# Early cast, halved transposes and a late eighth input group in a fused convolution, attention and FFN kernel

## The chip, the cores and the metric

The kernel runs on one core of a Trainium2 chip, alone. The metric is the device time in microseconds of one execution; several are made, and the median counts. The core has five engines with programs of their own, which meet through semaphores: the PE (TensorE, matrix products and transposes), VectorE (DVE), ScalarE (ACT), GpSimd (POOL) and SyncE (SP, which only issues transfers). SP, ACT and POOL can issue transfers; these run on 16 DMA engines.

## What is computed

An image batch x (16 samples of 32 x 32 pixels, 48 channels) passes 18 layers of a switch unit, then attention without softmax, then a feed-forward part in an 8-bit float format. Cut to what matters:

```
def switch(x, W1, ln_b, W2, b2, rs):              # x: (B, L, 48), four tokens are one row
    h = x.reshape(B, L // 4, 192)
    f = h @ W1                                    # 192 -> 384
    f = f - mean(f, axis=1) + ln_b                # over the rows of a sample
    f = f * rsqrt(mean(f * f, axis=1) + 1e-3)
    return sigmoid(rs) * h + CAND_W * (gelu(f) @ W2 + b2)

seq = x[:, z_order]                               # then, for 2 blocks: 4 units with a rotation
...                                               # of the order, 4 with the one back, 1 without
t = seq[:, inverse_order]
n = layernorm(t)                                  # over 48 channels
t = t + attention(n)                              # y = (q k^T / sqrt(8)) v for 6 heads, no softmax
n = layernorm(t)
h = relu(q_acc(q_acc(q_mul(n) @ q_mul(W1).T) + q_mul(b1)))      # q_mul: float8 e5m2, q_acc: float16
t = t + q_acc(q_acc(q_mul(h) @ q_mul(W2).T) + q_mul(b2))
```

## The kernel before

**Input.** `tok` holds the 16 samples, two transfers each, which SP and ACT issue (`load_x`, L223; samples 1, 3, 5, 7 by ACT, the others by SP). POOL issues the first unit's weights and then five loads of parameters, whose pieces are of 4 bytes each (`load_units` and the lines behind it, L510 to L523), and, when all of x is in, the weights of the other units. Two samples are a group. The PE turns each of the 8 groups with a permutation matrix (L590) into a bank pair of the tile `hidden`, groups in turns into slot 0 and 1; ACT copies the one bank to `xa`, VectorE the other to `xb` (`turned_in`, L284 and L388). Between these copies ACT and VectorE split the first weights and the first two steps' inputs into a high and a low part, and behind them they work on the parameters (`params`).

**Convolution.** 144 steps, one for each layer and group. A step's `first_product` (L594) is 15 matmuls of 512 columns into `hidden`; VectorE takes moments of it (`moment`, L457), POOL raises the variance to the power -1/2 (L528, `scale`), VectorE makes `shift`, ACT applies gelu (L335) and makes the high part g_h (L345), VectorE the low part g_l (L478). `second_product` (L618) is 15 matmuls into `switched`, and VectorE adds the kept part and writes the result. The PE's program is the first product of step n, then the second of step n - 1.

**Attention and FFN.** A pipeline of 17 turns. In turn i sample i is normalised (`NORM_1`), sample i - 1 goes through attention (`ATTEND`), i - 2 through the second norm (`NORM_2`), i - 3 through the first FFN product (`EXPAND`), i - 4 through the second (`REDUCE`). Each engine has the order of a turn's work written out by hand. The names that matter:

- PE: `small` with gram (L1166), `norm_ps` (L1175), the product with gram (L1183), which waits for ACT's copy of gram; `turn_next` (L1138), four transposes of the next sample into `turned_ps` (L1073, L1074); the second norm turned (L1125), `small` with the heads (L1205), the sums `y_ps` (L1135), the FFN's `h_ps` (L1119) around `mixed` (L1228).
- ACT: copy of `y_ps` (L907), `h` from `h_ps` (L891, two for each half) and one rectified half (L898), copies of gram, norm_t, spread_v (L919 to L926), the next sample (L882) and the second norm (L903).
- VectorE: `add_bias` (L971, h_b), `quantise` (L981, the cast h_q to 8 bits, which needs ACT's rectified half too), the moments of both norms (L948) and their spread (L953), `centre` (L957), gmat (L1021), y_b (L988), the first norm (L1033) and the sum with `mixed` (L1038).
- POOL, in this order: rstd of the first norm (L825), centred (L840), rstd of the second (L825), the second norm in 8 bits (L847, norm_8; the profile calls it norm), the result o (L832).

On VectorE a turn begins with the second half of a sample's FFN (`add_bias`), goes on with the moments of both norms, then the cast of that second half:

```
            if t.has(REDUCE):
                add_bias(t.i - REDUCE, t.slot(REDUCE), 1)
            ...
            if t.has(REDUCE):
                quantise(t.i - REDUCE, t.slot(REDUCE), 1)
```

Of the kernel before, what the change touches and what calls it, by code (L numbers as in the profile page):

```python
# [24 lines left out]
P = 128  # L25
BATCH, SIDE, CH = 16, 32, 48
# [3 lines left out]
PB = U4 - P  # L30
# [127 lines left out]
def convolution(nc, ctx, early, psum, x, w1, ln_bias, w2, b2, res_scale, perm, xa, xb, raw1a, prefetch):  # L158
# [59 lines left out]
    x_in = [sem(f"s_x_in{g}") for g in range(GROUPS)]  # L218
    raw_in = [sem(f"s_raw_in{i}") for i in range(2)]

    by_scalar = (1, 3, 5, 7)

    def load_x(queue, b):  # L223

        src = x[b].rearrange("(R r) (C c) h -> r R C (c h)", r=2, c=2)
        for r in range(2):
            queue.dma_start(tok[:, b, :, r, :], src[r]).then_inc(x_in[b // 2], 16)
# [3 lines left out]
    def sync(sp):  # L231
        sp.dma_start(perm_sb[:, :], perm).then_inc(S["perm_in"], 16)
        for b in range(BATCH):
            if b not in by_scalar:
                load_x(sp, b)

# [34 lines left out]
    def scalar(act):  # L271
# [12 lines left out]
        def turned_in(grp):  # L284

            act.wait_ge(S["turned"], 2 * grp + 1)
            for b in range(2):
                nc.scalar.copy(
                    xa[:, grp // 2, :].rearrange("p (r c g m b) -> p g b c r m", r=2, c=2, g=2, b=2)[:, grp % 2, b],
                    hidden[:, grp % 2, 0, :].rearrange("p (c b r m) -> p b c r m", c=2, b=2, r=2)[:, b],  # L290
# [27 lines left out]
        for grp in range(GROUPS):  # L318
# [11 lines left out]
            if grp == 5:  # L330
                params()
# [15 lines left out]
        for st in steps():  # L347
# [10 lines left out]
            for t in range(KT):  # L358
                if t == 1:
# [3 lines left out]
                    high_g(st, 0)  # L363
                gelu(st, t, 0)
# [4 lines left out]
    def vector(dve, meanwhile):  # L369
# [18 lines left out]
        def turned_in(grp):  # L388

            dve.wait_ge(S["turned"], 2 * grp + 2)  # L390
            for b in range(2):
                nc.vector.tensor_copy(
                    xb[:, grp // 2, :].rearrange("p (r c g m b) -> p g b c r m", r=2, c=2, g=2, b=2)[:, grp % 2, b],
                    hidden[0:PB, grp % 2, 1, :].rearrange("p (c b r m) -> p b c r m", c=2, b=2, r=2)[:, b],
# [15 lines left out]
        for grp in range(GROUPS):  # L410
# [69 lines left out]
        for st in steps():  # L480
# [5 lines left out]
            moment(st, 0)  # L486
            if st.since(1):
                low_g(st, -1, 1)
# [18 lines left out]
    def gpsimd(pool):  # L507
# [8 lines left out]

        load_units(0, 1)
        with nc.allow_non_contiguous_dma(reason="per-channel parameters, a few KB once"):
            pool.dma_start(lnb[:, :, :].rearrange("p u t -> p (u t)"),
                         ln_bias.rearrange("u (t p) -> p (u t)", p=P)).then_inc(S["par_in"], 16)  # L520
            for a, b, src in ((rs_a, rs_b, res_scale), (b2_a, b2_b, b2)):
                pool.dma_start(a[:, :], src[:, 0:P].rearrange("u c -> c u")).then_inc(S["par_in"], 16)
                pool.dma_start(b[:, :], src[:, P:U4].rearrange("u c -> c u")).then_inc(S["par_in"], 16)  # L523
# [50 lines left out]
    def tensor(pe, meanwhile):  # L574
# [4 lines left out]
        for grp in range(GROUPS):  # L579
            pe.wait_ge(x_in[grp], 64)  # L580
            if grp >= 2:
# [749 lines left out]
```

## Time and profile before

| | us |
|---|---|
| median of three runs | 1188.87 (1188.77 to 1189.94) |
| the profiled execution | 1189.27 |
| its span, first to last instruction | 1187.5 |
| PE busy | 1162.3 |
| VectorE busy | 1010.8 |
| ScalarE busy | 926.6 |
| GpSimd busy | 923.8 |

A span is the time from the first to the last instruction; the rest of an execution's time lies around it. Busy shares are means over stages with different limits, so each stage is read by itself. A row of the timeline gives the start, the time taken, the engine, the line and operation, out<-in by the program's names, how many instructions are merged in the row, and in brackets how long the engine had been idle before and what ended that. An f32 matmul stands as two instructions in the trace.

### The profile page before, as it was taken

The numbers are of one execution on the slowest core, as the hardware profiler recorded it, in microseconds if no ns is written. First come the engines' busy times: TensorE is split into PE (matmuls) and PEld (weight loads), VectorE is DVE, ScalarE is ACT, GpSimd is POOL, SyncE is SP. The second block draws the span as 40 slices with busy tenths as digits, with TensorE's granted clock in tenths as the row PEclk, the third lists the DMA queues.
The fourth block names the chain that finished last, engine by engine and source line by source line (L and its number), as shares of the span: only waits on it lengthen the run. The fifth ranks groups of instructions, "written<-read, shape, count | busy, mean of one in ns | idle before, by whom it ended". The sixth has DMA issues, their size and how long they took to land. (4 is left out here: it accounts for less than half of the span.)

```text
span 1187.5 us, 18398 instructions
## 1 busy us (share of the span) xinstructions
PE 1162.3 (98%) x5722; PEld 919.5 (77%) x5722; DVE 1010.8 (85%) x2114; ACT 926.6 (78%) x1873; POOL 923.8 (78%) x918
## 2 busy tenths in 40 slices
PE   8999999999999999999999999999999999999996
PEld 7788878778888877888888888888878887677664
DVE  3799999888888888888888888888888888858796
ACT  4888888888788878887888788878888887647675
POOL 5778877787777777777787778777789998748784
PEclk9999999999999999999999999999999999999898
DMA  8444444444444444202444444434444442000111
GB/s 184 119 107 107 124 116 112 117 120 112 107 107 121 119 109 121 64 1 54 107 118 122 108 121 117 109 107 107 118 122 108 122 117 54 1 2 21 28 28 35
DMA packets 88413, 112.58 MB, mean 95 GB/s; under 512 B 25579, under 2 KB 75132, under 8 KB 88316
## 3 DMA queue, kind: packets, MB, share of 16 engines
q1 hardware_dynamic: 84876, 106.47, 35.5%
q0 software_dynamic: 1264, 4.15, 1.3%
q10 hardware_dynamic: 2176, 0.79, 0.4%
q8 instruction: 47, 0.77, 0.3%
q14 instruction: 50, 0.41, 0.1%
HBM read 57.89 MB, written 53.48 MB: 94 GB/s over the span
## 5 line engine op out<-in xcount | busy, mean ns | idle before, releaser
L335 ACT ACTIVATE hidden<-hidden,shift,scale 128x256 f32<-128x256 f32 x864 | 431.3, 539 | 167.5 <-DVE shift L472 167.5
L528 POOL TENSOR_TENSOR scale<-power,half_power 128x6 f32<-128x6 f32 x144 | 191.2, 1328 | 145.3 <-DVE power L463 145.3
L478 DVE TENSOR_TENSOR g_l<-hidden,g_h 128x512 fp32r<-128x512 f32 x432 | 295.2, 683 | 3.1 <-ACT g_h L345 3.1
L457 DVE BATCH_NORM_STATS2 stats<-hidden 128x6 f32<-128x512 f32 x432 | 284.6, 687 | 0.7 <-PE hidden L616 0.7
L345 ACT CAST g_h<-hidden 128x512 fp32r<-128x512 f32 x432 | 253.8, 588 | 22.1 <-ACT hidden L335 0.7
L535 POOL TENSOR_TENSOR xb_hl<-xb,xb_hl 64x512 fp32r<-64x512 f32 (+1 forms) x168 | 191.0, 1143 | 54.8 <-DVE shift L472 45.6
L542 POOL TENSOR_TENSOR xa_l<-xa,xa_h 128x512 fp32r<-128x512 f32 (+1 forms) x168 | 193.6, 1159 | 11.3
L628 PE MATMUL switched<-g_h,w2a_h 128*128 128x512 f32 x432 | 173.7, 402 | 4.0 <-ACT g_h L345 2.8
L637 PE MATMUL switched<-g_l,w2b 128*128 128x512 f32 x432 | 171.7, 397 | 0.4
L629 PE MATMUL switched<-g_h,w2a_l 128*128 128x512 f32 x432 | 171.6, 397 | 0.0
L635 PE MATMUL switched<-g_h,w2b 128*128 128x512 f32 x432 | 171.0, 396 | 0.0
L616 PE MATMUL hidden<-xa_h,w1a_l 128*128 128x512 f32 x432 | 170.6, 395 | 0.0
L616 PE MATMUL hidden<-xb_hl,w1b_h 128*128 128x512 f32 x432 | 170.5, 395 | 0.0
L616 PE MATMUL hidden<-xb_hl,w1b_l 128*128 128x512 f32 x432 | 170.5, 395 | 0.0
L616 PE MATMUL hidden<-xa_l,w1a_h 128*128 128x512 f32 x432 | 170.5, 395 | 0.0
L616 PE MATMUL hidden<-xa_h,w1a_h 128*128 128x512 f32 x432 | 170.5, 395 | 0.0
L640 PE MATMUL switched<-g_l,w2a_h 128*128 128x512 f32 x432 | 124.2, 396 | 0.0
L551 POOL TENSOR_SCALAR keep_a<-xa,sig_a,cb_a 128x512 f32<-128x512 f32 (+1 forms) x168 | 122.7, 733 | 0.7 <-POOL scale L528 0.7
L551 POOL TENSOR_SCALAR keep_b<-xb,sig_b,cb_b 64x512 f32<-64x512 f32 (+1 forms) x168 | 121.4, 724 | 0.0
L628 PEld LDWEIGHTS switched<-g_h,w2a_h 128*128 128x128 f32 x432 | 81.3, 188 | 40.6 <-ACT g_h L345 18.4
L472 DVE TENSOR_TENSOR shift<-shifted,scale 128x6 f32<-128x6 f32 x144 | 24.0, 166 | 101.1 <-POOL scale L528 101.1
L450 DVE TENSOR_TENSOR part_b<-keep_b,switched 64x512 f32<-64x512 f32 x144 | 97.9, 680 | 6.2 <-PE switched L637 1.7
(143 smaller groups left out, 1837.1 us busy)
## 6 DMA issues: line engine op xcount, KB each, us to landing
swap<-new_a SPq DMA_DIRECT2D x64, 512.0 KB, 2.8
xa<-swap SPq DMA_DIRECT2D x128, 192.0 KB, 3.2
swap<-new_b SPq DMA_DIRECT2D x64, 256.0 KB, 3.5
xb<-swap SPq DMA_DIRECT2D x64, 192.0 KB, 4.0
xa<-swap SPq DMA_DIRECT2D x64, 128.0 KB, 3.5
xb<-swap SPq DMA_DIRECT2D x64, 64.0 KB, 3.7
out_dram<-o SPq DMA_DIRECT2D x32, 96.0 KB, 2.3
tok<-in_x_dram SPq DMA_DIRECT2D x24, 96.0 KB, 4.7
```

Source lines behind the costliest of these rows:

```text
L335: nc.scalar.activation(hidden[:, k, t, :].rearrange("p (l b) -> p b l", b=2)[:, b], hidden[:, k, t, :].rearrange("p (l b) -> p b l", b=2)[ ...
L345: nc.scalar.copy(g_h[:, k, t, :], hidden[:, k, t, :]).then_inc(S["gh"], 1)
L457: nc.vector.bn_stats(stats[:, k, t, :, :].rearrange("p b s -> p (b s)"), hidden[:, k, t, :]).then_inc(S["stat"], 1)
L478: nc.vector.tensor_tensor(g_l[:, k, t, :], hidden[:, k, t, :], g_h[:, k, t, :].bitcast(F32), ALU.subtract).then_inc(S["gl"], 1)
L528: nc.gpsimd.tensor_tensor(scale[:, st.slot(), :], power[:, st.slot(), :], half_power[:, :], ALU.pow).then_inc(S["rstd"], 1)
L535: last = nc.gpsimd.tensor_tensor(like(xb_hl[PB:P, k, :], layout, i), by_group(xb, st.pair(ahead), k, layout, i), like(xb_hl[0:PB, k, :].bi ...
L542: last = nc.gpsimd.tensor_tensor(like(xa_l[:, k, :], layout, i), by_group(xa, st.pair(ahead), k, layout, i), like(xa_h[:, k, :].bitcast(F3 ...
L551: last = nc.gpsimd.tensor_scalar(like(kept[:, st.slot(), :], layout, i), by_group(x_, st.pair(), st.slot(), layout, i), sig[:, u:u + 1], c ...
L616: last = nc.tensor.matmul(hidden[:, k, t, :], of(w, u)[:, t * P:(t + 1) * P], x_[:, k, :], start=i == 0, stop=i == len(passes) - 1)
L628: nc.tensor.matmul(switched[:, 0, :], of(w2a_h, u)[:, t, :], g_h[:, k, t, :], start=t == 0, stop=False)
L629: nc.tensor.matmul(switched[:, 0, :], of(w2a_l, u)[:, t, :], g_h[:, k, t, :], start=False, stop=False)
L637: done = nc.tensor.matmul(switched[:, 1, :], both[:, t, :], g_l[:, k, t, :], start=False, stop=t == KT - 1)
```

## The change

Four things are altered. The second half's cast (`quantise`) stands directly behind its `add_bias`, ahead of the moments of both norms. The four transposes of the next sample are two and two: the first two ahead of the product with gram, the others behind it, from turn 1 on. The eighth input group is turned behind the second step's first product, into `switched`; its copies stand among the first steps' work, on ACT behind the second g_h of step 0, on VectorE behind the first moments of step 1, and the PE's second product of step 0 waits for both. Samples 9 and 11 are issued by POOL, ahead of the first unit's weights, which wait for the second group's x; the parameters are issued by SP behind x.

```diff
-    by_scalar = (1, 3, 5, 7)
-
-    def load_x(queue, b):
+    by_scalar, by_gpsimd = (1, 3, 5, 7), (9, 11)
+    late = GROUPS - 1
...
     def sync(sp):
         sp.dma_start(perm_sb[:, :], perm).then_inc(S["perm_in"], 16)
         for b in range(BATCH):
-            if b not in by_scalar:
+            if b not in by_scalar + by_gpsimd:
                 load_x(sp, b)
+        with nc.allow_non_contiguous_dma(reason="per-channel parameters, a few KB once"):
+            sp.dma_start(lnb[:, :, :].rearrange("p u t -> p (u t)"),
+                         ln_bias.rearrange("u (t p) -> p (u t)", p=P)).then_inc(S["par_in"], 16)
+            for a, b, src in ((rs_a, rs_b, res_scale), (b2_a, b2_b, b2)):
+                sp.dma_start(a[:, :], src[:, 0:P].rearrange("u c -> c u")).then_inc(S["par_in"], 16)
+                sp.dma_start(b[:, :], src[:, P:U4].rearrange("u c -> c u")).then_inc(S["par_in"], 16)
...
             act.wait_ge(S["turned"], 2 * grp + 1)
+            bank = switched[:, 0, :] if grp == late else hidden[:, grp % 2, 0, :]
...
-        for grp in range(GROUPS):
+        for grp in range(late):
             turned_in(grp)
...
-            if grp == 5:
-                params()
+        params()
...
                     high_g(st, 0)
+                if n == 0 and t == 2:
+                    turned_in(late)
                 gelu(st, t, 0)
...
+            bank = switched[0:PB, 1, :] if grp == late else hidden[0:PB, grp % 2, 1, :]
...
-        for grp in range(GROUPS):
+        for grp in range(late):
             turned_in(grp)
...
             moment(st, 0)
+            if st.n == 1:
+                turned_in(late)
             if st.since(1):
                 low_g(st, -1, 1)
...
+        for b in by_gpsimd:
+            load_x(pool, b, x_soft[by_gpsimd.index(b)])
+        pool.wait_ge(x_in[1], 64)
         load_units(0, 1)
-        with nc.allow_non_contiguous_dma(reason="per-channel parameters, a few KB once"):
-            pool.dma_start(lnb[:, :, :].rearrange("p u t -> p (u t)"),
-                         ln_bias.rearrange("u (t p) -> p (u t)", p=P)).then_inc(S["par_in"], 16)
-            for a, b, src in ((rs_a, rs_b, res_scale), (b2_a, b2_b, b2)):
-                pool.dma_start(a[:, :], src[:, 0:P].rearrange("u c -> c u")).then_inc(S["par_in"], 16)
-                pool.dma_start(b[:, :], src[:, P:U4].rearrange("u c -> c u")).then_inc(S["par_in"], 16)
...
-        for grp in range(GROUPS):
-            pe.wait_ge(x_in[grp], 64)
-            if grp >= 2:
+        def turn(grp):
+            if 2 * grp + 1 in by_gpsimd:
+                pe.wait_ge(x_in[grp], 32)
+                pe.wait_ge(x_soft[by_gpsimd.index(2 * grp + 1)], 32)
+            else:
+                pe.wait_ge(x_in[grp], 64)
+            if 2 <= grp < late:
 
                 pe.wait_ge(S["init_a"], 2 * (grp - 1))
                 pe.wait_ge(S["init_b"], 2 * (grp - 1))
+            banks = switched if grp == late else hidden[:, grp % 2]
...
+        for grp in range(late):
+            turn(grp)
...
-            if isinstance(n, int) and n < 2:
-
-                pe.wait_ge(S["init_a"], 2 * (GROUPS - 1 + n))
-                pe.wait_ge(S["init_b"], 2 * (GROUPS - 1 + n))
+            if n == 0:
+
+                pe.wait_ge(S["init_a"], 2 * late)
+                pe.wait_ge(S["init_b"], 2 * late)
...
         for st in steps():
             first_product(st)
+            if st.n == 1:
+
+                turn(late)
+                pe.wait_ge(S["init_a"], 2 * GROUPS)
+                pe.wait_ge(S["init_b"], 2 * GROUPS)
             if st.since(1):
                 second_product(st, -1)
...
             if t.has(REDUCE):
                 add_bias(t.i - REDUCE, t.slot(REDUCE), 1)
+                quantise(t.i - REDUCE, t.slot(REDUCE), 1)
...
@@ -1008,8 +1032,6 @@
                 dve.wait_ge(S["t2"], t.i - NORM_2 + 1)
                 take_moments(t.i - NORM_2, t.slot(NORM_2), 1)
                 variance(dve, t.i - NORM_2, t.slot(NORM_2), 1)
-            if t.has(REDUCE):
-                quantise(t.i - REDUCE, t.slot(REDUCE), 1)
...
-    def turn_in(pe, s):
+    def turn_in(pe, s, c):
         a, b = sample(xa, s), sample(xb, s)
-        for c in range(2):
-            nc.tensor.transpose(turned[:, c * U4:c * U4 + P], a[:, c, :], eye[:, :])
-            done = nc.tensor.transpose(turned[:, c * U4 + P:(c + 1) * U4], b[:, c, :], eye[0:PB, 0:PB])
-        done.then_inc(S["tz"], 1)
+        nc.tensor.transpose(turned[:, c * U4:c * U4 + P], a[:, c, :], eye[:, :])
+        done = nc.tensor.transpose(turned[:, c * U4 + P:(c + 1) * U4], b[:, c, :], eye[0:PB, 0:PB])
+        if c == 1:
+            done.then_inc(S["tz"], 1)
...
-        def turn_next(t):
+        def turn_next(t, c):
 
             s = t.i + 1
-            pe.wait_ge(S["tok"], s)
-            pe.wait_ge(conv["evac_a"], STEPS - GROUPS + s // 2 + 1)
-            pe.wait_ge(conv["evac_b"], STEPS - GROUPS + s // 2 + 1)
-            turn_in(pe, s)
+            if c == 0:
+                pe.wait_ge(S["tok"], s)
+                pe.wait_ge(conv["evac_a"], STEPS - GROUPS + s // 2 + 1)
+                pe.wait_ge(conv["evac_b"], STEPS - GROUPS + s // 2 + 1)
+            turn_in(pe, s, c)
 
...
@@ -1175,6 +1200,8 @@
                     done = nc.tensor.matmul(norm_ps[:, j * PAD:(j + 2) * PAD],
                                             norm[:, k, j:j + 2, :].rearrange("p j c -> p (j c)"), eye[:, :], start=True, stop=True)
                 done.then_inc(S["nt_ps"], 1)
+            if 0 < t.i < BATCH - 1:
+                turn_next(t, 0)
             if t.has(ATTEND):
                 s, k = t.i - ATTEND, t.slot(ATTEND)
...
             if 0 < t.i < BATCH - 1:
-                turn_next(t)
+                turn_next(t, 1)
```

The order on the engines shows it at three places. On the PE, the end of step 1's first product (its last two matmuls) and what follows, before and now:

```order
L616 MATMUL hidden<-xa_h,w1a_h 128x512
L616 MATMUL hidden<-xa_l,w1a_h 128x512
L628 MATMUL switched<-g_h,w2a_h 128x512
L629 MATMUL switched<-g_h,w2a_l 128x512
L628 MATMUL switched<-g_h,w2a_h 128x512
```

```order
L634 MATMUL hidden<-xa_h,w1a_h 128x512
L634 MATMUL hidden<-xa_l,w1a_h 128x512
L605 MATMUL switched<-perm_sb,tok 128x128 x4
L605 MATMUL switched<-perm_sb,tok 64x128 x4
L646 MATMUL switched<-g_h,w2a_h 128x512
L647 MATMUL switched<-g_h,w2a_l 128x512
L646 MATMUL switched<-g_h,w2a_h 128x512
```

The eight turning matmuls stand between the first product of step 1 and the second of step 0 now; the one place fewer in front of step 0 does not show here. On VectorE, from a turn's first cast on in the attention stage, before and now:

```order
L981 CAST h_q<-h_b 96x2x512
L971 TENSOR_SCALAR h_b<-h,b_q 96x512
L948 BN_STATS moments<-res 128x6 x4
L953 TENSOR_SCALAR spread<-moments 128x8
L948 BN_STATS moments<-res 128x6 x4
L953 TENSOR_SCALAR spread<-moments 128x8
L981 CAST h_q<-h_b 96x2x512
L957 TENSOR_TENSOR centred<-res,moments 128x384
```

```order
L1004 CAST h_q<-h_b 96x2x512
L994 TENSOR_SCALAR h_b<-h,b_q 96x512
L1004 CAST h_q<-h_b 96x2x512
L971 BN_STATS moments<-res 128x6 x4
L976 TENSOR_SCALAR spread<-moments 128x8
L971 BN_STATS moments<-res 128x6 x4
L976 TENSOR_SCALAR spread<-moments 128x8
L980 TENSOR_TENSOR centred<-res,moments 128x384
```

The second cast moved from behind the second spread to directly behind the bias step h_b. On the PE in such a turn, from gram to the heads, before and now:

```order
L1166 MATMUL small<-norm 49x49 x8
L1175 MATMUL norm_ps<-raw1a,norm 128x128 x4
L1183 MATMUL small<-value,gram 49x288
L1073 MATMUL turned_ps<-raw1a,xa 128x128
L1074 MATMUL turned_ps<-raw1a,xb 128x64
L1073 MATMUL turned_ps<-raw1a,xa 128x128
L1074 MATMUL turned_ps<-raw1a,xb 128x64
L1125 MATMUL norm_ps<-eye,norm 128x128 x4
L1205 MATMUL small<-spread_v,mix_t 49x48 x6
```

```order
L1191 MATMUL small<-norm 49x49 x8
L1200 MATMUL norm_ps<-raw1a,norm 128x128 x4
L1094 MATMUL turned_ps<-raw1a,xa 128x128
L1095 MATMUL turned_ps<-raw1a,xb 128x64
L1210 MATMUL small<-value,gram 49x288
L1094 MATMUL turned_ps<-raw1a,xa 128x128
L1095 MATMUL turned_ps<-raw1a,xb 128x64
L1148 MATMUL norm_ps<-eye,norm 128x128 x4
L1232 MATMUL small<-spread_v,mix_t 49x48 x6
```

One transpose of each tile moved ahead of the product with gram (the fourth row from the sums of gram), the other two stayed behind it.

## Rows read from the trace of the kernel before

**Rows 1.** Busy time by stage: stretch, its length, engines (instructions), PEclk, DMA share, GB/s

```profile
100.00:500.00 400.00, 399.90 (x1717) 319.49 (x1716) 355.81 (x707) 327.33 (x645) 313.45 (x286) 1.00 0.44 112
...
1100.00:1187.50 87.50, 72.48 (x711) 52.20 (x709) 68.87 (x199) 57.74 (x117) 58.53 (x47) 0.89 0.14 31
```

**Rows 2.** The same view, two stretches of the loading; engines are PE, PEld, DVE, ACT, POOL

```profile
6.00:9.00 3.00, 2.16 (x9) 1.94 (x10) 0.00 (x0) 1.33 (x2) 2.17 (x4) 1.00 1.17 278
9.00:12.00 3.00, 3.00 (x15) 2.67 (x16) 0.75 (x2) 0.62 (x2) 0.00 (x0) 1.00 1.45 82
```

**Rows 3.** Timeline of the start, all engines: start, time taken, instruction, idle before

```profile
6.84 6.55 PE L590 MATMUL hidden<-perm_sb,tok 128*128 128x128 f32 x32 [1.33 <-DMA tok<-in_x_dram]
...
13.84 12.71 PE L590 MATMUL hidden<-perm_sb,tok 128*128 128x128 f32 x96 [0.45 <-DMA tok<-in_x_dram]
...
24.37 1.93 PEld L590 LDWEIGHTS hidden<-perm_sb,tok 128*128 128x128 f32 x16 [0.17 <-issue]
24.48 0.75 DVE L392 COPY xb<-hidden 64x256 f32<-64x256 f32 x2 [0.78 <-PE hidden L590]
...
26.48 0.51 PE L616 MATMUL hidden<-xa_h,w1a_l 128*128 128x512 f32 x1
...
34.54 0.50 PE L628 MATMUL switched<-g_h,w2a_h 128*128 128x512 f32 x1 [0.90 <-ACT g_h L345]
...
35.90 1.00 ACT L335 ACTIVATE hidden<-hidden,shift,scale 128x256 f32<-128x256 f32 x2
...
37.57 0.50 PE L628 MATMUL switched<-g_h,w2a_h 128*128 128x512 f32 x1 [0.78 <-ACT g_h L345]
```

**Rows 4.** Timeline of VectorE in one turn of the attention stage

```profile
1090.45 1.25 DVE L981 CAST h_q<-h_b 96x1024 fp8e5<-96x1024 f16 x1
1091.62 1.00 DVE L971 TENSOR_SCALAR h_b<-h,b_q 96x512 f16<-96x512 f16 x1
1092.54 0.73 DVE L948 BATCH_NORM_STATS2 moments<-res 128x6 f32<-128x96 f32 x4
...
1094.24 0.69 DVE L981 CAST h_q<-h_b 96x1024 fp8e5<-96x1024 f16 x1
...
1097.97 1.25 DVE L981 CAST h_q<-h_b 96x1024 fp8e5<-96x1024 f16 x1
```

**Rows 5.** Timeline of GpSimd in the same turn

```profile
1090.32 0.83 POOL L847 TENSOR_TENSOR norm<-centred,rstd 128x384 fp8e5<-128x384 f32 x1
1091.10 1.36 POOL L832 TENSOR_TENSOR o<-res,y_b 128x384 f32<-128x384 f32 x1
1093.55 1.65 POOL L825 TENSOR_TENSOR rstd<-spread,half_power 128x8 f32<-128x8 f32 x1 [1.09 <-DVE spread L953]
...
1097.84 0.83 POOL L847 TENSOR_TENSOR norm<-centred,rstd 128x384 fp8e5<-128x384 f32 x1
```

**Rows 6.** Timeline of ScalarE, the copies of y_ps in five turns

```profile
1103.54 0.48 ACT L907 CAST y<-y_ps 128x384 f16<-128x384 f32 x1 [1.15 <-PE y_ps L1135]
...
1113.90 0.48 ACT L907 CAST y<-y_ps 128x384 f16<-128x384 f32 x1 [0.54 <-PE y_ps L1135]
...
1121.60 0.48 ACT L907 CAST y<-y_ps 128x384 f16<-128x384 f32 x1 [0.54 <-PE y_ps L1135]
...
1128.86 0.48 ACT L907 CAST y<-y_ps 128x384 f16<-128x384 f32 x1 [0.54 <-PE y_ps L1135]
...
1151.19 0.48 ACT L907 CAST y<-y_ps 128x384 f16<-128x384 f32 x1 [0.80 <-PE y_ps L1135]
```

**Rows 7.** Timeline of the PE in a turn, from norm_ps to the transposes

```profile
1124.37 1.16 PE L1175 MATMUL norm_ps<-raw1a,norm 128*128 128x128 f32 x8
1125.73 0.65 PE L1183 MATMUL small<-value,gram 49*49 49x288 f32 x2 [0.21 <-ACT gram L919]
1126.32 0.33 PE L1073 MATMUL turned_ps<-raw1a,xa 128*128 128x128 f32 x1
...
1126.78 0.33 PE L1073 MATMUL turned_ps<-raw1a,xa 128*128 128x128 f32 x1
```

More of the change, by code:

```diff
@@ L218, in convolution, with load_x @@
     x_in = [sem(f"s_x_in{g}") for g in range(GROUPS)]
+    x_soft = [sem(f"s_x_soft{i}") for i in range(2)]
     raw_in = [sem(f"s_raw_in{i}") for i in range(2)]
-    by_scalar = (1, 3, 5, 7)
-    def load_x(queue, b):
+    by_scalar, by_gpsimd = (1, 3, 5, 7), (9, 11)
+    late = GROUPS - 1
+    def load_x(queue, b, landing=None):
         src = x[b].rearrange("(R r) (C c) h -> r R C (c h)", r=2, c=2)
         for r in range(2):
-            queue.dma_start(tok[:, b, :, r, :], src[r]).then_inc(x_in[b // 2], 16)
+            queue.dma_start(tok[:, b, :, r, :], src[r]).then_inc(landing or x_in[b // 2], 16)
     splits = {4 + i: (1 + i // 5, i % 5) for i in range(5 * (NU - 1))}
@@ L289, in turned_in @@
                     xa[:, grp // 2, :].rearrange("p (r c g m b) -> p g b c r m", r=2, c=2, g=2, b=2)[:, grp % 2, b],
-                    hidden[:, grp % 2, 0, :].rearrange("p (c b r m) -> p b c r m", c=2, b=2, r=2)[:, b],
+                    bank.rearrange("p (c b r m) -> p b c r m", c=2, b=2, r=2)[:, b],
                 ).then_inc(S["init_a"], 1)
@@ L393, in turned_in @@
                     xb[:, grp // 2, :].rearrange("p (r c g m b) -> p g b c r m", r=2, c=2, g=2, b=2)[:, grp % 2, b],
-                    hidden[0:PB, grp % 2, 1, :].rearrange("p (c b r m) -> p b c r m", c=2, b=2, r=2)[:, b],
+                    bank.rearrange("p (c b r m) -> p b c r m", c=2, b=2, r=2)[:, b],
                 ).then_inc(S["init_b"], 1)
@@ L589, in tensor @@
                         col = (2 * c + b) * P
-                        last = nc.tensor.matmul(hidden[0:hi - lo, grp % 2, bank, col:col + P], rows,
+                        last = nc.tensor.matmul(banks[0:hi - lo, bank, col:col + P], rows,
                                                 perm_sb[:, :], start=True, stop=True)
                 last.then_inc(S["turned"], 1)
+        for grp in range(late):
+            turn(grp)
         def first_product(st):
@@ L1082, in turn_first @@
         pe.wait_ge(conv_S["gl"], KT * (STEPS - 1))
-        turn_in(pe, 0)
+        turn_in(pe, 0, 0)
+        turn_in(pe, 0, 1)
         for i in range(2):
@@ L1177, in tensor @@
                 done.then_inc(S["nt_ps"], 1)
+            if 0 < t.i < BATCH - 1:
+                turn_next(t, 0)
             if t.has(ATTEND):
@@ L1185, in tensor @@
             if 0 < t.i < BATCH - 1:
-                turn_next(t)
+                turn_next(t, 1)
             if t.has(EXPAND):
```

## The prediction

> **What bounds the kernel now.** I read the page first (98% of the span has a matmul in flight), then the busy time of each engine by stage, then the timeline of the first 40 us engine by engine, and last the timeline of the attention and feed-forward stage, one turn at a time. Three stages have three different limits.
>
> From 100 to 500 us the PE is busy for 399.90 of 400 us [rows 1], and it is so from about 50 us to the end of the convolution. Whatever lets the first product begin sooner is therefore kept to the end of the convolution in full. Ahead of that stand the turns of the eight input groups: from the third on they follow each other at (24.37 - 13.84) / 5 = 2.11 us, and the first product starts 2.11 us behind the start of the eighth, at 26.48 [rows 3]. The third waited 0.45 us for its x. In the 3 us before it the DMA engines were busier than in the 3 us ahead of those (1.45 against 1.17) and yet moved 82 GB/s instead of 278 [rows 2]: of what had been issued by then only the five parameter loads consist of 4-byte pieces.
>
> The last 150 us are a pipeline of one sample a turn, and the PE no longer bounds it alone. ScalarE's copy of y_ps, one a turn, gives the period: 7.26 us from 1121.60 to 1128.86, and 29.59 / 4 = 7.40 us on average over the four turns to 1151.19 [rows 6]; h_q on VectorE comes back after 7.52 [rows 4]. These are two loops. In the long one VectorE and GpSimd hold each other up: the reader is to see the cast h_q take 1.25 us and the bias step h_b 1.00 us, while GpSimd's norm_8 and o run, and the same cast 0.69 us later in the turn [rows 4, 5]. h_b ends at 1092.62, 0.16 behind o (1091.10 + 1.36). Then the moments run, the spread goes to GpSimd's rstd at 1093.55, norm_8 comes 4.29 us behind that at 1097.84, and h_q stands at 1097.97, 0.13 us too late to be ahead of it, 7.52 us behind the last. In the short loop the PE waits for ScalarE's gram (0.21 us at 1125.73) and then runs four transposes, the turned second norm and the sums, on which ScalarE waits [rows 7].
>
> In this stretch the granted clock is also lower at times, 0.89 of the full 2.4 GHz on average from 1100 on [rows 1]: between the copies at 1103.54 and 1113.90 lie 10.36 us, about 2.9 more than in an even turn [rows 6].
>
> **The change part by part: the start.** The eighth group's turn (2.11 us) leaves the place ahead of the first product. That product now waits for the seventh group's copies instead, which earlier lay under the eighth's turn: VectorE's starts at 24.48 and takes 0.75 [rows 3], so the product can start at about 25.3. That is 26.48 - 25.3 = 1.2 us gained, not 2.1.
>
> The parameter loads go behind x on SP, the first weights behind the second group, two samples go to GpSimd's queue. The 0.45 us that the third group waited go away. At least nothing is gained (the weights or the two early samples take the same DMA time from the first groups); at most 1.5 us, since the first two groups took 13.84 - 6.84 = 7.0 us against 4.2 at the later pace [rows 3], if half of that goes. I take 0.45, the wait in the row. The parameters are wanted only when the seventh group is in, near 24 us, and SP's 20 transfers of x ahead of them are issued well before that, as its 24 are now. The weights are wanted by ScalarE behind the fourth group, near 17 us, and are issued when the second has landed.
>
> The eighth turn now stands behind the second step's first product. There the PE sat idle for 0.90 us until 34.54 and 0.78 until 37.57 [rows 3]. In the times of before: the product ends at 33.64, the turn lasts until 35.75, and then the second product waits for both copies of it. ScalarE's stands behind the second g_h, at 35.90 (where now the third pair of gelu starts), and takes as long as its twin on VectorE, about 0.7; VectorE's ends at about the same time. So the second product starts at 36.6 instead of 34.54, but its first four matmuls then find their inputs ready, and it is again the third g_h that ends last, 0.7 later than 37.57. Price 0.7; at most the whole turn, 2.1. VectorE's steps behind are 0.75 later too, and they lead to the next step's gelu, whose result the PE wants only behind a whole first product more.
>
> Start: -1.2 - 0.45 + 0.7 = -1.0 us (ends: -1.2 - 1.5 + 0.7 = -2.0, and -1.2 + 2.1 = +0.9).
>
> **The change part by part: the turns.** Half a sample's transposes move ahead of the PE's product with gram. Four transposes take 0.92 us (two 0.46, the start of the first to that of the third [rows 7]). The first two now lie where the PE waited: norm_ps ends at 1125.53, so they end near 1125.96 and the product starts there instead of at 1125.73, 0.23 late; behind it 0.46 are gone. The short loop goes from 7.26 to 7.0 us. ScalarE's and the PE's order is else unchanged, and no new wait stands on the PE: the wait for the previous sample's copy is the one that stood there before. Next to be late is the PE itself, busy then for nearly all of the 7.0.
>
> The second cast h_q moves ahead of both sets of moments. It takes 0.61 (0.69 with its end) [rows 4] and is wanted by the PE's y_ps only some 1.5 us later, so its own result hastens little. What counts is what it does to the loop of VectorE and GpSimd. It delays the moments, and with them GpSimd's rstd and norm_8, by 0.61 against the release of h_b; VectorE's own later steps stay where they are. So h_q, which came 0.13 us behind norm_8's start, comes 0.48 us ahead of it, and no longer waits for it. h_b, next in line, then mostly gets through as well, and the third of the kind, the moved cast, has to wait for ScalarE's second rectified half anyway. If it is met by o it is held as h_b is held now, which takes 1.00 us with the wait in it [rows 4]; a late cast delays gmat and with it the PE by up to as much, and I take 0.7. In a turn in which it isn't met the period is the PE's 7.0; in one in which it is, about 7.7. Taken by turns that is 7.35, and never is 7.0. Between these I take 7.2: 12 turns from the first y_ps copy to the thirteenth, each 7.40 - 7.2 = 0.2 us shorter, -2.4 us (ends 0 and 12 x 0.4 = -4.8).
>
> A rule bears on this. In the trace, VectorE's cast is not held by every GpSimd instruction: the one at 1094.24 lies wholly inside rstd (1093.55 to 1095.20) and takes 0.69 [rows 4, 5]. The Trainium skill, page SBUF — State Buffer, section "SBUF: two separate sides", says that VectorE and GpSimd share one pair of ports as an exclusive lock, held for the whole instruction by whichever comes first. For norm_8 and o the trace agrees; for rstd it does not, and the measurement decides. By the rule the cast would wait 0.96 us where it stands now and would be rid of that by the move; by the row it has no wait there to lose.
>
> **Sum.** -1.0 - 2.4 = -3.4 us. The profiled execution took 1189.27 us, 1.77 of it outside its span, and comes to 1185.9; the median of the runs is 0.40 lower, so 1185.5.
>
> **Rivals.**
> *The moved cast lengthens GpSimd's loop (slower).* That loop is now: o ends, h_b ends, moments, rstd, norm_8, o. With the cast between h_b and the moments it is 7.52 + 0.61 = 8.13 us. It decides if h_q still comes behind norm_8's start, that is, if VectorE is held by more than 0.48 us elsewhere in the turn (by ScalarE's y, for which it already waits in each turn). Then 12 x (8.13 - 7.40) - 1.0 = +7.8, 1196.6. For it speaks that the margin is thin; against it that both orders shift together.
> *The cast is held by o in most turns (no change).* The period stays near 7.40 and only the start counts: 1187.9.
> *The PE alone sets the turns, and the low clock near 1104 does not come.* Turns of 7.0 and 2.9 us less: -1.0 - 4.8 - 2.9 = -8.7, 1180.2. For it: the PE has fewer idle spots. Against it: nothing in the rows says what exactly set the clock off.
> *The cast already waits for rstd where it stands.* Were VectorE held by every GpSimd instruction, the move would take 0.96 us out of VectorE's turn, more than the 0.40 that the PE's 7.0 leave to be gained: -1.0 - 4.8 = -5.8, 1183.1. The cast's 0.69 inside rstd speaks against it [rows 4, 5]. This is what the page's rule quoted above would do.
> *The start does not do what it says.* Weights or parameters come late and hold ScalarE or VectorE; the start then gains nothing: 1186.5.
>
> **How the numbers follow.** Forecast 0.47, cast held by o 0.22, PE alone 0.16, GpSimd's loop 0.09, start without gain 0.05, cast waiting for rstd 0.01. This kernel's runs can tell 0.2% (2.4 us) from no change, so below 1186.5 counts as faster. Faster: 0.44 of the forecast's 0.47, 0.16, 0.04 of the start without gain, and 0.01, together 0.65. Same: 0.22 + 0.03 + 0.01 = 0.26. Slower: 0.09. The range goes from the PE-alone case to a little above the no-change one: 1180.2 to 1188.4. It leaves out GpSimd's loop and the tails.
>
> **What would show it.** Start: the first product near 25 us, third group without a wait, the second product's third pair 0.7 us later than before against it. Turns: the first h_q cast at 0.7 us instead of 1.25; rstd starting 1.7 us behind the end of o where the loop has closed again, which would be the slower rival; y_ps copies 7.0 to 7.4 us apart; PE without the 0.21 us wait for gram. The prediction is wrong if h_q stays at 1.25, or if the PE waits for gmat in each turn.

## The result and the profile after

| | before | after |
|---|---|---|
| median, us | 1188.87 (5 executions) | 1179.27 (1177.20 to 1184.53, 5 executions) |
| ratio, 95% interval | | 0.9916 [0.9890, 0.9942] |
| timed again beside the experiments | 1188.91 | 1178.62, 0.9913 [0.9882, 0.9945] |
| the profiled execution | 1189.27 | 1184.53 |
| its span | 1187.5 | 1182.7 |
| mean granted clock of an execution, median | 0.991 (94 executions beside the experiments) | 0.996 (11 executions) |

The change saves 10 us where 3.4 were forecast, and the time lies 0.9 us below the range. The profiled execution is the slowest of its five. First its busy time by stretch, for rows 1 and 2 (the columns are those of rows 1):

```profile
9.00:12.00 3.00, 3.00 (x25) 2.62 (x24) 1.44 (x4) 0.67 (x2) 2.29 (x4) 1.00 1.19 289
...
1100.00:1182.70 82.70, 70.56 (x747) 50.03 (x745) 65.45 (x205) 61.60 (x125) 67.21 (x52) 0.96 0.15 34
```

The DMA engines now move 289 GB/s between 9 and 12 us instead of 82 [rows 2], and from 1100 us on the granted clock is 0.96 of 2.4 GHz instead of 0.89 [rows 1]. The start, for rows 3 (the PE, then ScalarE and VectorE; the fourth fence is the PE of the kernel before):

```profile
5.45 14.25 PE L605 MATMUL hidden<-perm_sb,tok 128*128 128x128 f32 x96
20.64 2.15 PE L605 MATMUL hidden<-perm_sb,tok 128*128 128x128 f32 x16 [0.95 <-DVE xb L403]
23.83 0.47 PE L634 MATMUL hidden<-xa_h,w1a_l 128*128 128x512 f32 x1 [1.04 <-DVE xb L403]
...
30.79 2.07 PE L605 MATMUL switched<-perm_sb,tok 128*128 128x128 f32 x16
36.11 0.80 PE L646 MATMUL switched<-g_h,w2a_h 128*128 128x512 f32 x1 [3.25 <-ACT xa L297]
...
41.24 0.40 PE L634 MATMUL hidden<-xa_h,w1a_l 128*128 128x512 f32 x1
```

```profile
27.22 0.21 ACT L321 ACTIVATE sig_a<-rs_a 128x6 f32<-128x6 f32 x1 [4.74 <-DMA b_b<-in_L_conv_b_dram]
```

```profile
27.64 0.18 DVE L411 COPY ln<-lnb 128x18 f32<-128x18 f32 x1 [4.06 <-ACT sig_b L322]
...
28.53 1.89 DVE L468 BATCH_NORM_STATS2 stats<-hidden 128x6 f32<-128x512 f32 x3
```

```profile
40.24 0.39 PE L616 MATMUL hidden<-xa_h,w1a_l 128*128 128x512 f32 x1
```

Six groups are turned without a wait by 19.70 us. The first product starts at 23.83 instead of 26.48 [rows 3]. Then ScalarE waits 4.74 us for the last parameter load, VectorE's moments come 4.7 us behind the product's start, and the PE waits 3.25 us ahead of the second product. Of its 2.65 us lead this start keeps nothing: the third step's first product begins at 41.24 instead of 40.24. Behind the wait, from 36.1 to 39.5 us, the granted clock is also at half (1.2 of 2.4 GHz).

A turn, for rows 4, 5 and 7: VectorE, GpSimd, the PE.

```profile
1116.30 0.68 DVE L1004 CAST h_q<-h_b 96x1024 fp8e5<-96x1024 f16 x1
1116.90 0.34 DVE L994 TENSOR_SCALAR h_b<-h,b_q 96x512 f16<-96x512 f16 x1
1117.94 0.69 DVE L1004 CAST h_q<-h_b 96x1024 fp8e5<-96x1024 f16 x1 [0.71 <-ACT h_b L921]
```

```profile
1114.91 2.10 POOL L848 TENSOR_TENSOR rstd<-spread,half_power 128x8 f32<-128x8 f32 x1
1117.16 0.83 POOL L870 TENSOR_TENSOR norm<-centred,rstd 128x384 fp8e5<-128x384 f32 x1
1117.95 1.45 POOL L855 TENSOR_TENSOR o<-res,y_b 128x384 f32<-128x384 f32 x1
1119.58 1.65 POOL L848 TENSOR_TENSOR rstd<-spread,half_power 128x8 f32<-128x8 f32 x1 [0.17 <-DVE spread L976]
```

```profile
1116.82 1.16 PE L1200 MATMUL norm_ps<-raw1a,norm 128*128 128x128 f32 x8
1117.82 0.27 PE L1094 MATMUL turned_ps<-raw1a,xa 128*128 128x128 f32 x1
...
1118.22 0.68 PE L1210 MATMUL small<-value,gram 49*49 49x288 f32 x2
1118.84 0.33 PE L1094 MATMUL turned_ps<-raw1a,xa 128*128 128x128 f32 x1
```

In this turn the first h_q takes 0.68 us instead of 1.25, h_b 0.34 instead of 1.00 [rows 4]; GpSimd waits 0.17 us for spread instead of 1.09 [rows 5]; the PE's wait for gram is gone [rows 7]. The copies of y_ps, for rows 6; below them the first and the thirteenth of before:

```profile
1077.85 0.48 ACT L930 CAST y<-y_ps 128x384 f16<-128x384 f32 x1 [0.54 <-PE y_ps L1158]
...
1084.74 0.48 ACT L930 CAST y<-y_ps 128x384 f16<-128x384 f32 x1 [0.54 <-PE y_ps L1158]
...
1092.52 0.48 ACT L930 CAST y<-y_ps 128x384 f16<-128x384 f32 x1 [0.54 <-PE y_ps L1158]
...
1099.88 0.48 ACT L930 CAST y<-y_ps 128x384 f16<-128x384 f32 x1 [0.54 <-PE y_ps L1158]
...
1149.04 0.48 ACT L930 CAST y<-y_ps 128x384 f16<-128x384 f32 x1 [0.54 <-PE y_ps L1158]
...
1163.54 0.48 ACT L930 CAST y<-y_ps 128x384 f16<-128x384 f32 x1 [1.66 <-PE y_ps L1158]
```

```profile
1073.60 0.48 ACT L907 CAST y<-y_ps 128x384 f16<-128x384 f32 x1 [0.54 <-PE y_ps L1135]
...
1167.47 0.48 ACT L907 CAST y<-y_ps 128x384 f16<-128x384 f32 x1 [1.66 <-PE y_ps L1135]
```

After two slow turns (7.78, 7.36) the period is (1149.04 - 1099.88) / 7 = 7.02 us; no interval of 10.36 comes. The first copy to the thirteenth takes 85.69 us; before, it took 93.87. That is 8.2 us in this pair of traces. In the second trace of the changed kernel (after_again, below), it is 4.1: the first copy to the thirteenth takes 89.73 us there.

### The profile page after: what moved, and what is told of

Its sections match the earlier page's. It is cut to its first block and busy times, and to the rows that moved or that the text cites. A ratio compares the mean times of both kernels' runs of the same rounds, so it can differ in the third digit from the quotient of the medians.

```text
span 1182.7 us, 18399 instructions
## 1 busy us (share of the span) xinstructions
PE 1158.7 (98%) x5722; PEld 917.0 (78%) x5722; DVE 1004.1 (85%) x2114; ACT 926.5 (78%) x1873; POOL 925.2 (78%) x917
```

## The experiments

**The change taken apart.** turns_only has the early cast and the halved transposes with the old start, cast_only and halves_only have one of the two, start_only has the start with the old turns; start_2 is start_only timed again: start_only's profiled execution took 2880.52 us, which is left out below and not explained here.

cast_only:

```diff
                 add_bias(t.i - REDUCE, t.slot(REDUCE), 1)
+                quantise(t.i - REDUCE, t.slot(REDUCE), 1)
...
-            if t.has(REDUCE):
-                quantise(t.i - REDUCE, t.slot(REDUCE), 1)
```

halves_only:

```diff
+            if 0 < t.i < BATCH - 1:
+                turn_next(t, 0)
             if t.has(ATTEND):
...
             if 0 < t.i < BATCH - 1:
-                turn_next(t)
+                turn_next(t, 1)
```

> The kernel before with both changes of the turns (the early cast and the halved transposes) and the old start. Theory, from the trace of the changed kernel: VectorE and GpSimd no longer hold each other up, the PE alone sets a turn of 7.0 us, and the low clock near 1104 us does not come. Then twelve turns take 84 to 86 us instead of 93.9 and the time is 8 us less than before, near 1181. Rival: the turns bring only the 2.4 us that were forecast and the rest of the gain is the start's: 1186.5.

> The kernel before with the early cast alone. Theory: the cast breaks the long loop of VectorE and GpSimd (7.52 us), the first cast h_q takes 0.7 us instead of 1.25, and the short loop of PE and ScalarE stays at 7.26: y_ps copies 7.26 us apart, some 12 x 0.14 = 1.7 us less in the turns, and up to 2.9 more if the low clock does not come; 1184 to 1187. Rival, the moved cast delays GpSimd's moments: turns of 7.7 to 8.1, 1193 to 1197. Rival, the cast changes nothing without the transposes: 1188.9.

> The kernel before with the halved transposes alone. Theory: the long loop of VectorE and GpSimd is still there, h_q still takes 1.25 us and comes behind the start of norm_8, so the turns stay between 7.26 and 7.52 us and the time within 1 us of the kernel before, 1188 to 1189; the PE's wait for gram (0.21 us) goes and one elsewhere takes its place. Rival, the PE's short loop is the one that counts: turns of 7.0 us and 1181 to 1184.

> The kernel before with the whole change of the start and its old turns. Theory, from the trace of the changed kernel: the first product starts 2.6 us sooner, but the parameters land late (ScalarE takes them up at 27.2 us), the first power comes only 0.5 us sooner, and the PE waits 3 us ahead of the second product; the time is 0 to 1.5 us less, 1187.5 to 1189. Rival: the profiled execution is a bad one, and the start brings 4 us or more in the others: below 1185.

> start_only once more, for a trace that can be read and more executions. Theory: 1 to 2 us less than the kernel before; the second step's first product comes 1 to 3 us sooner than in the kernel before where the clock stays up, depending on when the last parameters land; the turns are those of before, 7.26 to 7.52 us with the low clock near 1104. Rival: the start brings 4 us or more, and the halves simply add up to the 10 us.

| | median, us | ratio, 95% interval |
|---|---|---|
| turns_only | 1185.81 | 0.9959 [0.9944, 0.9975] |
| cast_only | 1188.28 | 0.9986 [0.9971, 1.0001] |
| halves_only | 1192.38 | 1.0011 [0.9999, 1.0024] |
| start_only | 1187.33 (11 executions) | 0.9987 [0.9969, 1.0005] |
| start_2 | 1186.58 | 0.9976 [0.9953, 0.9999] |

Each half of the turns' change alone leaves one loop standing. With the halved transposes alone the PE waits for VectorE's second cast, and the first is still held, 1.24 us (timeline of halves_only, the PE and VectorE):

```profile
1089.76 0.56 PE L1136 MATMUL y_ps<-w_t,h_q 96*128 96x48 fp8e5 x16 [0.60 <-DVE h_q L981]
```

```profile
1085.13 1.24 DVE L981 CAST h_q<-h_b 96x1024 fp8e5<-96x1024 f16 x1
```

With the cast alone the first h_q is free (0.68 us), but the moved one is still held (0.83 to 1.42 us in each turn from 1082 on), and the PE waits for gram (timeline of cast_only):

```profile
1126.67 0.65 PE L1182 MATMUL small<-value,gram 49*49 49x288 f32 x2 [0.21 <-ACT gram L919]
```

The copies of y_ps come 7.52 us apart in most turns of halves_only (1090.35 to 1097.87), which is the long loop of the prediction. In cast_only the 7.26 of the short loop (1122.54 to 1129.80) comes in four of ten turns, the others take up to 7.66, and the average is 7.42, no less than before. Only both changes together give turns of 7.02. In time, too, neither half alone shows a gain, and both show 0.41% (4.9 us). That is under the 8 us expected: the trace of turns_only has the same 85.6 us from first to thirteenth copy, but the rest of an execution varies by some us. The start alone brings 1.5 and 2.9 us by the ratios of its two timings; the first can't be told from nothing.

**Do the parts add up?**

> The changed kernel as it is, timed again beside the runs below. If the two halves of the change simply add up (0.41% from the turns alone and 0.13% from the start alone), the ratio to the kernel before is 0.9946; if they help each other, it stays at the 0.992 that was seen first.

The ratio is 0.9913 [0.9882, 0.9945]. The product of the parts is 0.9946 with start_only, just above that interval, and 0.9935 with start_2, inside it; the parts have intervals of their own. That they help each other is not shown.

**The parameters.** params_first lets GpSimd wait for the parameters ahead of the other units' weights; params_behind does the opposite.

```diff
         pool.wait_ge(x_in[GROUPS - 1], 64)
+        pool.wait_ge(S["par_in"], 16 * 5)
         load_units(1, NU - 1)
```

```diff
+                if b is b2_b:
+                    sp.wait_ge(x_in[late], 64)
                 sp.dma_start(b[:, :], src[:, P:U4].rearrange("u c -> c u")).then_inc(S["par_in"], 16)
```

> The changed kernel with one wait more: GpSimd starts the big loads of the other units' weights only when the five parameter loads have landed. Theory: the last parameter load, issued at 19.1 us, lands as late as 27.2 us because those big loads are issued at 18.9 us and its pieces queue behind them; with the wait it lands near 21.5 us, ScalarE and VectorE work on the parameters under the last input groups, the first moments start 1.7 us behind the first product, near 25.5 us instead of 28.5, and the time is 2 to 3 us below the changed kernel. Rival: the pieces are slow by themselves, or the late eighth turn sets the second product anyway; then the time is within 0.7 us of the changed kernel.

> The changed kernel with the suspected cost made sure: SP issues the fifth parameter load only when all of x has landed, so that it always comes behind GpSimd's first big load of the other units' weights. Theory, that this order is what costs 7 us in the executions of the changed kernel at 1184 to 1186 and is lucky in those at 1175 to 1180: the last parameters land at 27 us or later in every execution, the PE waits 3 us or more ahead of the second product, and all executions are at 1181 or above, the median near 1184. Rival, the spread of the changed kernel's executions has nothing to do with the parameters: the median stays within 2 us of the changed kernel's 1179.

The mechanism is there. The view of the DMA issues from 14 to 28 us gives the mean time to landing; the changed kernel, and below it turns_filled, which has the same start:

```profile
raw1a<-in_L_conv_W_dram POOLq DMA_DIRECT2D x1, 960.0 KB, 7.9
...
b_b<-in_L_conv_b_dram SPq DMA_DIRECT2D x1, 1.5 KB, 8.1
```

```profile
b_b<-in_L_conv_b_dram SPq DMA_DIRECT2D x1, 1.5 KB, 2.5
```

In the first trace the 1.5 KB are issued 0.2 us behind GpSimd's 960 KB, in the second ahead of them. The other traces agree: 6.5 to 7.3 us where the 1.5 KB come behind (after_again, params_behind, turns_filled_2, turns_idle), 2.4 where they come ahead (params_first, start_2). In params_first they land in time, and the second product starts 3.2 us sooner than in the trace of the changed kernel (timeline of params_first):

```profile
32.93 0.50 PE L647 MATMUL switched<-g_h,w2a_h 128*128 128x512 f32 x1 [1.09 <-ACT xa L297]
```

In time it shows little: 1178.37 us, 0.9900 [0.9881, 0.9919], not told apart from the changed kernel. And params_behind, late in every execution, has a median of 1179.66 (1176.83 to 1185.70), 0.9915: the theory that this order makes the difference between the executions falls. Their spread goes with the granted clock: of the 11 of the changed kernel the two at 0.997 took 1174.83 and 1175.43 us, the one at 0.991 1186.17.

**The late turn.** no_late is params_first with all eight groups ahead of the first product; the code of the late turn goes with it, and ScalarE's work on the parameters stands behind the seventh group's copy.

```diff
-    late = GROUPS - 1
+    late = GROUPS
```

> params_first with all eight groups turned ahead of the first product again, the new order of the loads kept. Theory: the late turn is worth what the forecast gave it, 1.2 us gained ahead of the first product less 0.7 behind it: this kernel is 0.5 us slower than params_first. Rival: the exposed late turn costs as much as it frees or more, and this kernel is as fast as params_first or up to 1 us faster.

1180.28 us, 0.9919 [0.9897, 0.9940]: 1.9 us above params_first, with intervals that overlap. The rows give the size, timeline of the PE in no_late and in params_first (the seventh group, and the third pair of the second product):

```profile
20.39 4.25 PE L603 MATMUL hidden<-perm_sb,tok 128*128 128x128 f32 x32 [0.87 <-DVE xb L402]
...
35.66 0.69 PE L644 MATMUL switched<-g_h,w2a_h 128*128 128x512 f32 x1 [0.78 <-ACT g_h L354]
```

```profile
19.63 2.15 PE L606 MATMUL hidden<-perm_sb,tok 128*128 128x128 f32 x16 [0.90 <-DVE xb L403]
...
34.43 0.50 PE L647 MATMUL switched<-g_h,w2a_h 128*128 128x512 f32 x1 [0.30 <-ACT g_h L353]
```

The third pair comes 1.23 us sooner in params_first; 0.76 of that is already there at the seventh group, ahead of the late turn. That leaves 0.5 us for it, as expected.

**The low clock.** Three kernels put idle products where the PE waits, one makes it wait. halves_warm and turns_filled, ahead of y_ps (8 products on halves_only, 4 on the changed kernel; turns_filled_2 is the latter again):

```diff
+                else:
+                    for _ in range(4):
+                        nc.tensor.matmul(y_ps[:, 384:512], warm_w, warm_x[:, 0:128], start=True, stop=True)
                 reduce(s, k)
```

turns_idle, at the same place:

```diff
+                else:
+                    pe.wait_ge(V["centred"][0], t.i + 1)
                 reduce(s, k)
```

no_late_filled, in the first second product:

```diff
             for t in range(KT):
+                if n == 0:
+                    for _ in range(5 if t == 0 else 4):
+                        nc.tensor.matmul(switched[:, 1, 0:384], of(w1a_h, u)[:, 0:P], of(w1a_h, u), start=True, stop=True)
                 pe.wait_ge(S["gh"], KT * n + t + 1)
```

> The halved transposes alone (turns of 7.03 and 7.52 us) with eight idle products of 128 columns put ahead of y_ps in each turn, where the PE waits 0.60 us for h_q in every second turn. Their results are not used. Theory that the PE's waits bring the low clock of 1106 to 1113 us: it stays at full speed through the turns, and the time is 3 to 5 us below the halved transposes alone, near 1187. Rival, the low clock there has another cause: it comes all the same, and the added products cost 0 to 0.5 us in the turns without a wait, 1192 to 1196.

> The changed kernel with four idle products of 128 columns in each turn ahead of y_ps (results not used), about 0.4 us, so that a turn takes as long as before, 7.4 us, but with the PE at work. Theory, the PE alone sets the turns: y_ps copies 7.4 us apart, 12 x 0.4 = 4.8 us more than the changed kernel, near 1184, and still under the kernel before, since the PE's waits and with them part of the low clock stay away (mean granted clock 0.994 to 0.996 against 0.991). Rival, another engine sets the turns at 7.0: the products lie in its shadow and the time is that of the changed kernel. Rival, the low clock goes with the length of a turn and not with waits: the clock falls back to 0.991 and the time to 1188.

> turns_filled once more, on the same chip as turns_idle. Theory: turns of 7.57 us without low clock among them, mean granted clock 0.995, 1185 us. Rival: same clock and time as turns_idle.

> The changed kernel with one wait more on the PE: y_ps waits in each turn for VectorE's centred, which ends some 0.5 us after the PE would begin. A turn then takes about 7.5 us, as in turns_filled, but the PE stands idle for 0.5 us of it. Theory, that waits of this size bring the low clock: low stretches come back among the turns, the mean granted clock goes from 0.995 to about 0.991, and the time lies 3 to 5 us above turns_filled_2, near 1189. Rival, the clock does not hang on the PE's waits: both kernels have the same clock and the same time within 1 us.

> no_late with idle products of 384 columns in the PE's three waits ahead of and inside the first second product (0.91, 0.78 and 0.78 us near 32 to 35 us; results overwritten). Theory that the PE's waits bring the low clock of 35.8 to 39.2 us: it stays away, 1.5 us less than no_late, mean granted clock 0.996 to 0.998 in most executions. Rival, the low clock there does not hang on these waits: same time as no_late or up to 0.5 us more, clock 0.992 to 0.996 as there.

| | median, us | ratio, 95% interval | mean granted clock of an execution, median |
|---|---|---|---|
| before (94 executions) | 1189.55 | | 0.991 |
| halves_only | 1192.38 | 1.0011 [0.9999, 1.0024] | 0.990 |
| halves_warm | 1195.31 | 1.0048 [1.0030, 1.0065] | 0.992 |
| turns_filled | 1185.24 | 0.9981 [0.9959, 1.0003] | 0.995 |
| turns_filled_2 | 1185.06 | 0.9963 [0.9941, 0.9985] | 0.995 |
| turns_idle | 1193.24 | 1.0033 [1.0012, 1.0054] | 0.988 |
| no_late | 1180.28 | 0.9919 [0.9897, 0.9940] | 0.994 |
| no_late_filled | 1178.88 | 0.9908 [0.9889, 0.9927] | 0.996 |

70 us of turns by busy time, in this order before, after, turns_filled and turns_idle (PE busy first, PEclk third from the end):

```profile
1085.00:1155.00 70.00, 65.83 (x666) 48.28 (x666) 59.57 (x181) 52.61 (x107) 55.75 (x45) 0.95 0.12 27
```

```profile
1085.00:1155.00 70.00, 67.62 (x719) 48.46 (x718) 59.89 (x198) 58.23 (x119) 66.85 (x51) 1.00 0.13 29
```

```profile
1085.00:1155.00 70.00, 67.53 (x734) 50.82 (x732) 61.50 (x187) 53.66 (x111) 58.94 (x46) 1.00 0.13 30
```

```profile
1085.00:1155.00 70.00, 63.11 (x626) 46.84 (x626) 58.07 (x175) 49.84 (x102) 51.61 (x43) 0.90 0.12 27
```

turns_filled answers two questions. Its turn takes 7.37 and 7.77 us by turns, 0.55 more on average than 7.02, for four products that take 0.50 together: nothing hides them, so the PE sets the turn there, but for a wait of 0.24 us for VectorE's norm in every second one. And though its turns are longer than the 7.40 of before, the clock stays at 1.00 in these 70 us, and it is faster than the kernel before by 2.3 and 4.4 us (the ratios of its two timings; the first can't be told from nothing). The start's 1.5 to 2.9 us less 12 x 0.17 = 2 us for the longer turns would make -0.5 to 0.9; some 1.4 to 4.9 us are left for the clock, an estimate as wide as its terms.

turns_idle did not come out as meant: its wait of up to 1.5 us made a turn of 8.2 us instead of 7.6, so the 8 us between the two times are mostly the longer turn. But the clock fell to half four times in these 70 us, and the mean granted clock of its executions is 0.988 against 0.995. Among the turns of before it falls twice, from 1104.0 to 1110.9 and from 1158.6 to 1162.1; in the two traces of turns_filled it stays up from the first copy of y_ps until 1168 and later, when the filled waits are over. halves_warm was no clean test: the eight products overfilled a wait of 0.60 us (turns of 7.81), and low stretches came all the same, near 1094 and 1166, which stays unexplained. Nor does each wait bring one. In the trace of cast_only the PE waits twelve times for 0.2 to 0.4 us between 1080 and 1155, and yet the clock is 1.00 (the third figure from the end):

```profile
1070.00:1160.00 90.00, 84.86 (x901) 61.45 (x900) 77.46 (x240) 71.25 (x146) 75.45 (x58) 1.00 0.11 26
```

In the start the filled waits bring the clock back too: between 22 and 45 us it is 0.93 in no_late and 1.00 in no_late_filled, in which the PE doesn't wait there:

```profile
22.00:45.00 23.00, 20.53 (x89) 15.77 (x88) 14.62 (x38) 15.06 (x31) 14.68 (x15) 0.93 0.51 150
```

```profile
22.00:45.00 23.00, 22.81 (x105) 18.15 (x105) 15.77 (x40) 15.74 (x31) 17.04 (x16) 1.00 0.53 151
```

The two times can't be told apart, so this rests on one trace of each. Without such products the traces agree: where the PE waits 2.2 to 3.3 us ahead of the second product (after, after_again, params_behind, turns_filled_2, turns_idle), a low stretch follows in all five; where it waits 1.09 (params_first, turns_filled, start_2), in none. With the old start and its waits of 0.8 to 0.9 us it follows in four traces (turns_only, cast_only, halves_only, halves_warm) and not in that of before. So the PE's waits bring the low clock, though not each wait and not in each execution. The Trainium skill, page TensorE: Matmul & The Clock Gate, section "Part 1: The HAM clock gate", says that the clock is gated by how busy the array is; the pairs with filled and idle waits agree.

## Why the prediction was wrong

**The step that failed is the low clock, which the sum puts at nothing.** Both loops were there as described, and with both changes the turn can go down to 7.02. But the turns were priced at 12 x 0.2 = 2.4 us from even turns alone. The 2.9 us near 1104 stood in a rival with "nothing in the rows says what exactly set the clock off"; the second low stretch of before, at 1158.6, is not in the rows at all. The rows did show the PE's waits, and the filled and idle turns show that these matter. In the trace of before twelve even turns of 7.40 us would take 88.8 us; they took 93.87, 5.1 more, most of it in the turns with the two low stretches. The trace of after has no low stretch among these turns.

All executions together say the same. An execution's span times its mean granted clock is an estimate of what it would take with the clock at full throughout. It is 1176.5 us on average before (94 executions) and 1172.0 for the changed kernel (11): of the 10.1 us between their mean times 4.4 are left, about 1 more than the forecast's 3.4, and 5.6 go with the clock. The estimate takes the PE to be what bounds the low stretches, which no run here tests.

**The period of 7.2 us was near, but not for the reason given.** The step was "Taken by turns that is 7.35, and never is 7.0. Between these I take 7.2": I feared that o would hold the moved cast in half of the turns. In the trace of after the average is 85.69 / 12 = 7.14, though in the even turns it is 7.02. There the cast is held in the first three turns and again in the last. The casts and GpSimd's norm_8 and o, from the timelines of the changed kernel:

```profile
1081.86 1.42 DVE L1004 CAST h_q<-h_b 96x1024 fp8e5<-96x1024 f16 x1 [0.75 <-ACT h_b L921]
...
1089.17 1.35 DVE L1004 CAST h_q<-h_b 96x1024 fp8e5<-96x1024 f16 x1 [0.34 <-ACT h_b L921]
```

```profile
1081.82 0.91 POOL L855 TENSOR_TENSOR o<-res,y_b 128x384 f32<-128x384 f32 x1
...
1089.15 0.83 POOL L870 TENSOR_TENSOR norm<-centred,rstd 128x384 fp8e5<-128x384 f32 x1
1089.93 1.36 POOL L855 TENSOR_TENSOR o<-res,y_b 128x384 f32<-128x384 f32 x1
```

At 1081.86 the cast comes 0.04 us behind o, waits for it and takes 1.42; the next copy of y_ps comes after 7.78. At 1089.17 it meets norm_8, and the next comes after 7.36. From 1103.89 on it starts at most 0.1 us ahead of o, takes 0.69, and o waits instead (1.36 to 1.46 against 0.91), which holds nobody up.

In the second trace of the same kernel (after_again) the fourth meeting goes the other way:

```profile
1100.74 1.45 DVE L1004 CAST h_q<-h_b 96x1024 fp8e5<-96x1024 f16 x1 [0.72 <-ACT h_b L921]
```

```profile
1100.73 0.91 POOL L855 TENSOR_TENSOR o<-res,y_b 128x384 f32<-128x384 f32 x1
```

The cast comes 0.01 us behind o, is held again, and so it goes on: the cast is held in all twelve turns (0.97 to 1.45 us), and outside its low stretch turns of 7.78, 7.36 and 6.98 follow each other, 7.37 on average. Of the other traces with both changes of the turns, params_behind has six held casts ahead of its even turns and turns_only two, and each has one more in the last. So 0.01 us decides the share of held casts, from three in twelve to all, and the forecast's half, and with it the 7.2, was a fair middle by luck.

**The start, forecast -1.0 us, came to -1.5 and -2.9 alone.** The first product was to begin near 24.85 and began at 23.83. The term that was too small is the 0.45 for the loads, with its bound of 1.5: in the place of 82 GB/s came 289, and six groups are turned by 19.70 where before it was 13.84 + 4 x 2.11 = 22.28 [rows 3], 2.6 us. The first product is no more than 2.65 sooner, though the late turn was to add 1.2: the seventh group then waits 0.95 us for VectorE's copy. The step "SP's 20 transfers of x ahead of them are issued well before that" named SP's queue and missed GpSimd's: once x lands sooner, its 960 KB are issued sooner too, ahead of the last parameters. That is the rival of the start without gain, in the executions in which it happens. The late turn was priced at -1.2 + 0.7, and the rows of params_first and no_late give -0.5.

**The rivals.** The PE alone with no low clock near 1104, 1180.2 at 0.16, is what the trace of after shows, and its time is the nearest; the trace of after_again has the held casts and one low stretch (a turn of 9.11). GpSimd's loop did not lengthen: it waits 0.17 us. The cast held in most turns did happen in after_again, with its period of 7.4, and in cast_only. That the cast already waited for rstd fell too: the first h_q lies inside rstd and takes 0.68.

The rule of the Trainium skill, page SBUF — State Buffer, section "SBUF: two separate sides", says that whichever of the two starts first has the shared ports for its whole instruction. The trace agrees for the cast against o in both directions, and for the cast behind norm_8. It does not for the cast against rstd: 0.68 us inside rstd, 0.69 elsewhere.

## What to carry to other kernels

Two loops of nearly equal length hide each other: break both before judging either, since each half alone measured as nothing. Where two engines meet within hundredths of a microsecond, one trace is not enough: look at a second before a pattern is called settled. When waits of the PE go, add the low-clock stretches behind such waits to the sum as a term, not as an afterthought. When loads are made faster, look at what is issued upon their landing, and what small transfer then stands behind it.

## What had not been expected

A transfer of 1.5 KB took 2.5 or 8.1 us to land, depending on whether it was issued just ahead of or just behind 960 KB on another queue. Executions of one kernel differ by 11 us (1174.83 to 1186.17), with the granted clock (0.997 to 0.991); 0.2% of the time is told apart only with many of them.
